# Dispatch logits of a soft mixture of experts: feature chunks of 96 and 96 against 128 and two halves of 64

**Trace summary.** How to read it: one execution, slowest core, us unless ns; L and a number is a source line. 1 busy time by engine, 2 the same in 40 slices (tenths; PEclk the granted TensorE clock), 3 DMA queues, 4 the chain that set the end, 5 groups by cost and what they waited for, 6 DMA issues and landing times.

```text
span 481.3 us, 10117 instructions; the slowest of 8 cores (476.4 to 481.3 us)
## 1 busy us (share of the span) xinstructions
PE 458.9 (95%) x3914; PEld 431.7 (90%) x3914; DVE 334.8 (70%) x883; ACT 233.4 (49%) x584; POOL 92.3 (19%) x110
## 2 busy tenths in 40 slices
PE   7899899999999999999998889899999997999997
PEld 7788899989999899899998869799999996999996
DVE  2696979888889798887955588765786656345221
ACT  1355576766847867587694454333433431433000
POOL 1250215104141051231510141401102102000000
PEclk9999999999999999999999999999999998999999
DMA  8610001805405032030198439999999999982011
GB/s 199 188 51 3 1 1 49 231 4 142 143 24 164 1 96 89 18 118 1 50 252 257 147 72 314 310 294 296 285 273 288 282 325 278 245 204 55 25 40 37
DMA packets 20615, 70.43 MB, mean 146 GB/s; under 512 B 2456, under 2 KB 13576, under 8 KB 16376
## 3 DMA queue, kind: packets, MB, share of 16 engines
q1 hardware_dynamic: 19320, 68.57, 50.3%
q10 hardware_dynamic: 1248, 1.22, 1.1%
HBM read 51.08 MB, written 6.08 MB: 119 GB/s over the span
## 4 chain that ended last, share of the span: by engine, by line
PE 62%; DMA 14%; DVE 12%; issue 5%; ACT 4%; POOL 2%; SPq 0%; DVEq 0%; ACTq 0%; POOLq 0%
DMA ein<-ys 12%; PE ps L1413 9%; PE ps L752 8%; PE ps L1319 7%; PE ps L813 7%; PE ps L1287 5%; PE ps L416 4%; PE ps L494 4%; PE ps L530 3%; PE ps L1300 3%; PE ps L787 2%; DMA posb<-in_pos 2%; PE ps L515 2%; PE ps L457 2%; ACT S L571 2%
## 5 line engine op out<-in xcount | busy, mean ns | idle before, releaser
L1331 ACT ACTIVATE hid<-ps,b1T 128x128 f32<-128x128 f32 x192 | 53.1, 375 | 89.4 <-PE ps L1319 47.6
L1319 PE MATMUL ps<-wbuf,hid 128*128 128x192 f32 x384 | 65.4, 327 | 0.8 <-DVE ys L1379 0.8
L571 ACT ACTIVATE S<-S,mn 99x99 f32<-99x99 f32 x192 | 61.8, 409 | 8.8 <-DVE mn L667 8.8
L1319 PEld LDWEIGHTS ps<-wbuf,hid 128*128 128x128 f32 x384 | 62.0, 190 | 1.2 <-issue 1.0
L1287 PE MATMUL ps<-xs,wbuf 128*128 128x128 f32 x384 | 50.6, 282 | 2.1 <-issue 2.1
L1287 PEld LDWEIGHTS ps<-xs,wbuf 128*128 128x128 f32 x384 | 46.5, 194 | 4.7 <-issue 2.6
L1132 POOL TENSOR_TENSOR Td<-LT,tok_bc 128x396 f32<-128x396 f32 x32 | 33.5, 1077 | 89.1 <-ACT tok_bc L833 89.1
L1368 DVE TENSOR_SCALAR xs<-ps,gT,bT 128x128 f32<-128x128 f32 x96 | 32.1, 402 | 25.9 <-PE ps L1269 25.9
L813 PE MATMUL ps<-xn,E 99*128 99x193 f32 x256 | 47.7, 329 | 1.9 <-ACT E L847 1.2
L752 PE MATMUL ps<-xn2T,phiT 96*128 96x198 f32 x256 | 47.0, 334 | 1.3 <-ACT xn2T L538 0.6
L752 PEld LDWEIGHTS ps<-xn2T,phiT 96*128 96x128 f32 x256 | 42.4, 190 | 2.7 <-ACT xn2T L538 2.3
(11 more groups left out here) (127 smaller groups left out, 788.8 us busy)
## 6 DMA issues: line engine op xcount, KB each, us to landing
wbuf<-in_w SPq DMA_DIRECT2D x32, 1152.0 KB, 15.1
ein<-xs SPq DMA_DIRECT2D x32, 192.0 KB, 2.9
combine_scratch<-Td SPq DMA_DIRECT2D x6, 792.0 KB, 5.1
ein<-ys SPq DMA_DIRECT2D x24, 193.0 KB, 15.9
wbuf<-in_xT SPq DMA_DIRECT2D x7, 594.0 KB, 8.9
wbuf<-combine_scratch SPq DMA_DIRECT2D x4, 792.0 KB, 17.9
LT<-combine_scratch SPq DMA_DIRECT2D x2, 792.0 KB, 20.4
cys<-ys SPq DMA_DIRECT2D x8, 193.0 KB, 12.9
```

The costliest lines, as they stand in the source:

```text
L571: p = act.activation(s, s, ACT.Exp, bias=mn[:, t, n:n + 1], scale=-1.0)
L1319: mm = pe.matmul(ps[:, out_bank(p), u * EMB:(u + 1) * EMB], hid[p % 2][:, u, c, :], ew2[p % NW][:, u, c, :], start=(c == 0), stop=(c == HC ...
L1331: g = act.activation(hid[p % 2][:, u, m, :], ps[:, hidden_bank(p, u), m * 128:(m + 1) * 128], ACT.Gelu, bias=b1T[:, m, 2 * p + u:2 * p + u ...
```

**Timings so far.**

| what | value |
|---|---|
| median of 3 runs | 482.64 us (481.61 to 483.73) |
| profiled execution, span of the slowest core | 481.3 us |
| spans of the 8 cores | 476.4 to 481.3 us |
| PE (matmul) busy | 458.9 us, 95% |
| DVE busy | 334.8 us, 70% |
| ACT busy | 233.4 us, 49% |
| POOL busy | 92.3 us, 19% |
| chain that ended last | PE 62%, DMA 14%, DVE 12%, issue 5%, ACT 4% |

**Task.**

```python
phi_n = phi * rsqrt(sum(square(phi), axis=0, keepdims=True) + EPS_NORM)
logits = einsum('bmd,npd->bmnp', x, phi_n)          # 198 tokens x 1024 slots, over 192 features
D = softmax(logits, axis=1)                         # over the tokens: dispatch
C = softmax(logits.reshape(bsz, m, n * p), axis=-1) # over the slots: combine
Xs = einsum('bmd,bmnp->bnpd', x, D)
hdn = layernorm(Xs) * ln_g + ln_b
hdn = gelu(einsum('bnpd,ndh->bnph', hdn, w1) + b1)
Ys = einsum('bnph,nhd->bnpd', hdn, w2) + b2
Y = einsum('bsd,bms->bmd', Ys, C)
```

**Modification.** The chunks of features become 0 to 127 and 64 to 191, both 128 rows high. They overlap by 64 features, so that features 0 to 63 lie in the lower half of the first, and 128 to 191 in the upper half of the second. A step makes four slot tiles in two banks. The tiles of its first bank take the whole first chunk and the upper half of the second; those of the second bank take the whole second chunk and the lower half of the first. The products over 64 features are issued in turn for the two banks, on different rows of the array. The turn of the normed tokens makes 128 rows for each chunk. The logits' banks and the orders of all three engines change.

```diff
-        phiT = sbp(phase_a, "phiT", [FC, 2, SJ, 128])
+        phiT = sbp(phase_a, "phiT", [128, 2, SJ, 128])
...
-        xn2T = sbp(phase_a, "xn2T", [FC, 2, TOK])
+        xn2T = sbp(phase_a, "xn2T", [128, 2, TOK])
...
+            def turn_wide(pe, i, src, bank, ready, done):
+
+                pe.wait_ge(ready, i + 1)
+                for t in range(2):
+                    for c in range(2):
+                        mm = pe.transpose(ps[:, bank, c * TOK + t * TT:c * TOK + (t + 1) * TT],
+                                          src[0:TT, t, c * REST:c * REST + 128], ident[0:TT, 0:TT])
+                mm.then_inc(done, 1)
...
-            return k if i == B - 1 else (6, 7, 5, 3)[k]
+            return k if i == B - 1 else (6, 7, 3, 4)[k]
...
-                if k == 3 and i < LAST:
+                if k == 2 and i < LAST:
 
                     pe.wait_ge(S_masked, (i + 2) * GROUPS * 2)
-                for j in (2 * k, 2 * k + 1):
-                    for c in range(2):
-                        mm = pe.matmul(ps[:, logits_bank(i, k), (j % 2) * TOK:(j % 2 + 1) * TOK], phiT[:, c, j, :],
-                                       xn2T[:, c, :], start=(c == 0), stop=(c == 1))
-                mm.then_inc(LT_ready, 1)
+
+
+                for u in range(2):
+                    for b in range(2):
+                        pe.matmul(ps[:, logits_bank(i, k + b), u * TOK:(u + 1) * TOK], phiT[:, b, 2 * (k + b) + u, :],
+                                  xn2T[:, b, :], start=(u == 0), stop=False)
+                for u in range(2):
+                    for b in range(2):
+                        half = slice((1 - b) * REST, (2 - b) * REST)
+                        mm = pe.matmul(ps[:, logits_bank(i, k + b), u * TOK:(u + 1) * TOK],
+                                       phiT[half, 1 - b, 2 * (k + b) + u, :], xn2T[half, 1 - b, :],
+                                       start=False, stop=(u == 1))
+                        if u == 1:
+                            mm.then_inc(LT_ready, 1)
...
-        PE_ORDER = ["a.s0", "a.v", "n.x3", "a.s1", "e.embed0", "e.embed1", "m.turn2", "a.s2", "m.l0", "m.l1", "m.l2",
-                    "a.p0", "e.turn1", "m.l3", "e.q0", "e.q1", "e.q2", "a.p1", "m.dturn", "a.w0", "a.p2", "m.tokmax",
-                    "m.x0", "a.w1", "m.x1", "m.spread", "a.proj", "m.x2"]
-        ACT_ORDER = ["a.s0", "m.turn2", "a.s1", "m.l0", "m.l1", "m.l2", "a.p0", "e.turn1", "m.l3", "a.s2", "a.p1",
-                     "m.dturn", "a.p2", "e.qk", "m.spread", "m.x0", "m.x1", "m.x2", "e.v", "m.combine", "m.x3"]
-        DVE_ORDER = ["a.s0", "n.x3", "a.s1", "m.norm2", "e.embed", "a.s2", "e.norm1", "m.slot0", "m.slot1", "m.shift1",
-                     "m.slot2", "m.shift2", "e.spread0", "e.spread1", "m.tokpart", "a.weigh0", "m.tokmax", "a.weigh1",
-                     "m.x0", "e.k", "a.proj", "m.x1", "m.x2"]
+        PE_ORDER = ["a.s0", "a.v", "n.x3", "a.s1", "e.embed0", "e.embed1", "m.turn2", "a.s2", "m.l0", "a.p0", "m.l2",
+                    "e.turn1", "a.p1", "e.q0", "e.q1", "e.q2", "a.w0", "m.dturn", "a.p2", "m.tokmax", "m.x0", "a.w1",
+                    "m.spread", "m.x1", "a.proj", "m.x2"]
+        ACT_ORDER = ["a.s0", "m.turn2", "a.s1", "m.l1", "m.l0", "a.p0", "m.l2", "m.l3", "e.turn1", "a.p1", "a.s2",
+                     "m.dturn", "a.p2", "e.qk", "m.spread", "m.x0", "m.x1", "m.combine", "m.x2", "e.v", "m.x3"]
+        DVE_ORDER = ["a.s0", "n.x3", "m.norm2", "a.s1", "e.embed", "a.s2", "m.slot0", "e.norm1", "m.slot1", "m.slot2",
+                     "m.shift1", "m.shift2", "e.spread0", "e.spread1", "m.tokpart", "a.weigh0", "m.tokmax",
+                     "a.weigh1", "m.x0", "e.k", "m.x1", "a.proj", "m.x2"]
...
-                    wait_past(pe, LT_copied, 4 * (i - 1) + 3)
...
-                    pe_att.turn(pe, i - 1, xn2(i - 1), 5, xn2_ready, xn2T_ready)
+                    pe_att.turn_wide(pe, i - 1, xn2(i - 1), 5, xn2_ready, xn2T_ready)
...
+    phi = np.asarray(inputs['L0_ffn_phi']).reshape(groups // 2, per_group, 2, npx, emb).transpose(
+        4, 0, 2, 3, 1).reshape(emb, groups, ROWS)
...
+        'phiT': np.stack([phi[0:ROWS], phi[emb - ROWS:]], axis=1),
```

More of the change, by code:

```diff
@@ L144, in vit_tower @@
         PT = sbp(phase_a, "PT", [TT, 3, HEADS, TT])
-        phiT = sbp(phase_a, "phiT", [FC, 2, SJ, 128])
+        phiT = sbp(phase_a, "phiT", [128, 2, SJ, 128])
         rest_sign = sbp(phase_a, "rest_sign", [128, 1])
-        phisum = sbp(phase_a, "phisum", [FC, 2, NPX])
-        phirs = sbp(phase_a, "phirs", [FC, 2, NPX])
+        phisum = sbp(phase_a, "phisum", [128, 2, NPX])
+        phirs = sbp(phase_a, "phirs", [128, 2, NPX])
         parity = sbp(phase_a, "parity", [128, 1])
@@ L177, in xn2 @@
             return xn2_all[:, 2 * (i % 2):2 * (i % 2) + 2, :]
-        xn2T = sbp(phase_a, "xn2T", [FC, 2, TOK])
+        xn2T = sbp(phase_a, "xn2T", [128, 2, TOK])
         slot_max = sbp(phase_a, "slot_max", [128, SJ])
-        E = sbp(phase_a, "E", [TT, 2, SLOTS])
+        E = sbp(phase_a, "E", [128, 2, SLOTS])
         rz = sbp(phase_a, "rz", [128, SJ])
@@ L207, in vit_tower @@
         phin_ready = sem("phin_ready")
-        phisq = E[0:FC, :, :].rearrange("p c (j q) -> p c j q", j=SJ)
+        phisq = E[:, :, :].rearrange("p c (j q) -> p c j q", j=SJ)
         posadd = xn1[:, :, :]
@@ L258, in setup_phi_pool @@
                                phisum[:, :, :].rearrange("f c p -> f (c p)"),
-                               minus_half[0:FC, :], ALU.pow).then_inc(phirs_ready, 1)
+                               minus_half[:, :], ALU.pow).then_inc(phirs_ready, 1)
         def setup_dve(dve):
@@ L296, in setup_phi_dve @@
                 v_ = phiT[:, c, :, :].rearrange("f j (p n) -> f j p n", p=NPX)
-                dve.tensor_tensor(v_, v_, phirs[:, c, :].unsqueeze(1).unsqueeze(3).broadcast_to([FC, SJ, NPX, GE]),
+                dve.tensor_tensor(v_, v_, phirs[:, c, :].unsqueeze(1).unsqueeze(3).broadcast_to([128, SJ, NPX, GE]),
                                   ALU.mult).then_inc(phin_ready, 1)
@@ L433, in qk @@
             @staticmethod
+            def turn_wide(pe, i, src, bank, ready, done):
[5 more added lines that the diff above has]
+                mm.then_inc(done, 1)
+            @staticmethod
             def qk(pe, i, j):
@@ L537, in turn @@
                 act.wait_ge(ready, i + 1)
-                act.activation(dst[0:FC, :, :], ps[0:FC, bank, 0:2 * TOK].rearrange("p (c t) -> p c t", c=2),
+                rows = dst.shape[0] // 32 * 32
+                act.activation(dst[0:rows, :, :], ps[0:rows, bank, 0:2 * TOK].rearrange("p (c t) -> p c t", c=2),
                                ACT.Copy).then_inc(done, 1)
@@ L813, in dispatch @@
                         mm = pe.matmul(ps[:, 6 + k % 2, (j % 2) * (EMB + 1):(j % 2 + 1) * (EMB + 1)],
-                                       E[:, t, j * 128:(j + 1) * 128], xn2(i)[:, t, :],
+                                       E[0:TT, t, j * 128:(j + 1) * 128], xn2(i)[:, t, :],
                                        start=(t == 0), stop=(t == 1))
@@ L846, in dispatch @@
                     act.wait_ge(TdT_ready, 2 * i + t + 1)
-                    act.activation(E[:, t, :], ps[0:TT, 4 + 2 * t:6 + 2 * t, :].rearrange("p k n -> p (k n)"),
+                    act.activation(E[0:TT, t, :], ps[0:TT, 4 + 2 * t:6 + 2 * t, :].rearrange("p k n -> p (k n)"),
                                    ACT.Exp).then_inc(E_ready, 1)
@@ L854, in last_dispatch @@
                 act.wait_ge(Xs_ready, LAST * 4)
-                act.activation(E[:, :, 2 * k * 128:2 * (k + 1) * 128],
+                act.activation(E[0:TT, :, 2 * k * 128:2 * (k + 1) * 128],
                                ps[0:TT, LAST_TURN_BANK[k], :].rearrange("p (t n) -> p t n", t=2),
@@ L958, in vit_tower @@
         PE_FIRST = ["e.embed0", "e.embed1", "a.s0", "a.v", "a.s1", "a.s2", "a.p0", "e.turn1", "a.p1", "e.q0", "e.q1",
-                    "a.w0", "e.q2", "a.p2", "a.w1", "a.proj"]
-        ACT_FIRST = ["a.s0", "a.s1", "a.p0", "a.v", "e.turn1", "a.p1", "a.s2", "a.p2", "e.qk", "e.v"]
-        DVE_FIRST = ["e.embed", "a.s0", "a.s1", "a.s2", "e.norm1", "e.phi", "a.weigh0", "e.spread0", "e.spread1",
+                    "e.q2", "a.w0", "a.p2", "a.w1", "a.proj"]
+        ACT_FIRST = ["a.s0", "a.s1", "a.p0", "a.v", "e.turn1", "a.p1", "a.s2", "e.qk", "a.p2", "e.v"]
@@ L962, in vit_tower @@
+        DVE_FIRST = ["e.embed", "a.s0", "a.s1", "a.s2", "e.norm1", "e.phi", "e.spread0", "e.spread1", "a.weigh0",
                      "a.weigh1", "e.k", "a.proj"]
[L963 to L971, removed]
+        PE_LAST = ["a.s0", "a.v", "n.x3", "a.s1", "m.turn2", "a.s2", "m.l0", "a.p0", "m.l2", "a.p1", "a.p2", "a.w0",
+                   "m.dturn", "a.w1", "m.x0", "a.proj", "m.x1", "m.x2", "m.x3", "z.turn2", "z.l0", "z.l2", "z.d0",
+                   "m.tokmax", "z.d1", "z.x0", "z.d2", "m.spread", "z.d3", "z.x1", "z.x2"]
@@ new lines, in vit_tower @@
```

(9 more changed lines are left out.)

**Predicted.** TensorE was taken to bound the kernel where the change acts. 482.6 us less 8.2 for six images and 1.3 for the last two, plus 1.3 for new waits, gave about 474.5 us, range 470.5 to 480.0.

**Effect.** The kernel now needs 1.0% less time.

The changed kernel takes 478.71 us (median of 4 runs, 478.26 to 479.42) beside 482.89 us for the kernel before: a ratio of 0.9898 between the runs, with a 95% interval of 0.9862 to 0.9934 (the two medians alone give 0.9913). It is faster by 4.2 us, half of the 8.2 us forecast, and inside the stated range. Medians and ratios here leave out slow runs, in which the cores of one die ran longer at a lower granted clock or which took over 1.5% more than the fastest run of their kernel.

A forecast was written before the change was run, and what follows sets the result against it.

The forecast's parts named there:

- 8.2 us forecast: Full images' stage: six of eight images, at 1.37 us of TensorE work each, take 8.2 us off the end.
- the stated range: Whole kernel: predicted time between 470.5 and 480.0 us, around 474.5 us.
- TensorE binds the images' stage: Between 60 and 210 us TensorE is busy 29.7 of every 30 us, so shortening its work shortens the stage.
- VectorE would not bind in its place: Same stage: VectorE, at 86% busy, leaves room for TensorE's shortening before it or a wait binds.
- the logits shrink by 11.0 us: Logits products on TensorE: from 47.0 to 36.0 us over eight images, 1.37 us per image.
- 0.53 of a whole one: Logits: price of a paired 64-row product, from 26.9 us against 50.6 us for 128-row products of the same width.
- new waits cost 1 to 1.5 us: Four slot tiles reach ScalarE at once and slack to VectorE shrinks: 1 to 1.5 us set against the gain.
- the last two images give 1.3 us: Last two images, a stage with waits: half of their 2.7 us of saved TensorE work counts, 1.3 us.
- Burst copies: Rival: bursts of logits copies delay the dispatch turn, about 2 us idle in eight turns; about 487 us, slower at 0.08.

**Why the prediction held in part.**

**Main cause.** The kernel is faster because pairs of 64-row products run side by side on TensorE, and by 4.2 us only because the arrangement that makes the pairs possible gives back more than half of that. With the halves put on the same rows, and all else as in the changed kernel, the half products took 25.7 us in place of 15.1 and the kernel 488.40 us in place of 478.71; the mean span of its eight cores was 482.70 in place of 474.15 us. So the pairs are worth some 9 to 10 us, and the new steps and orders without them cost 1.35% (ratio 1.0135, 1.0091 to 1.0179).

**That TensorE binds the images' stage** was right: its busy time stayed at 29.5 of 30 us, and the turn (one round of the order, per image) shrank from 31.3 to 30.8 us. That VectorE would not bind in its place held as well; one wait for it did arise.

**That the logits shrink by 11.0 us** was the first step that missed, in size: they shrank by 6.8 us, from 47.0 to 25.1 + 15.1 = 40.2. The forecast priced a half product at 0.53 of a whole one, a mean over the experts' blocks of 12 records, and put no price on going from one height to another. With whole and half products alternating twice as often in a step, the step took 2.81 us in place of 2.42: each change of height costs 0.2 us. The marginal cost of a half record, 0.085 us against 0.168, is even a little under the 0.53 assumed. What was left out is that the logits of an image now are four blocks of changing height, where they were two of one height. The Trainium skill, page "TensorEngine Tiling (Array Packing)", section "Key Properties", says that changing the tiling mode, and not just the tile, drains TensorE; the trace agrees in that each change cost 0.2 us, and that the weight loads stood idle for 0.23 us ahead of each block of halves.

**That new waits cost 1 to 1.5 us** was too low for the wait that came, and its place was not seen. VectorE's order now has the slot maxima ahead of the norm of the next image's tokens. The norm then ran beside GpSimd's shift (its subtraction of the slot maxima), took 1.85 us instead of 0.66, and TensorE waited 0.34 us for it in every turn, 2.0 us in six. With the norm put back first, it took 0.66 us, the wait was gone and the turn fell from 30.8 to 30.46 us. Against this an old wait of TensorE, 0.23 us in each turn for VectorE's copy of queries and keys (1.4 us in six), went with the new orders, so that the waits of the steady turns grew by 0.6 us in all. The Trainium skill, page "Advanced Engine Details and Errata", section "VectorE Performance Modes", says that GpSimd's instructions and VectorE's two-port ones block each other; the norm that ended 0.12 us behind the shift agrees with that. That the norm ran with two ports, no run here shows.

**That the last two images give 1.3 us** failed. From the sixth transpose of token maxima (one per image) to the experts' first product it was 55.6 to 56.8 us before and 55.9 to 59.6 us after. The coarser steps left no logits between the last two turns of probabilities, and TensorE idled 1.77 us there, and 2.8 us in place of 0.86 ahead of the experts. Behind these gaps the granted clock fell on some cores: the same 16 transposes took 3.73 us on core 1 and 1.99 us on core 0. With both gaps filled by products that nobody reads, the clock was 1.00 on all cores from 240 to 290 us, and the stretch from first scores to the experts was 255.1 us on every core, against 255.9 to 259.6. So the clock took 0.8 to 4.5 us of a core, 1.9 on the mean. The kernel before had such falls too (0.83 to 0.91 in a stretch between 260 and 290 us on five cores), and they are its longer times: 56.7 to 56.8 us on those five, 55.6 on the other three. At a steady clock the last images thus take 55.1 us against 55.6, a gain of 0.5 where 1.3 were counted.

**Burst copies** that hold up the dispatch turn, the way in which it might have ended slower, did not occur: no wait of TensorE for the shifted logits shows in the steady turn.

**The sum, closed.** At a steady clock the stretch from first scores to the experts is 259.4 us before (on three cores) and 255.1 after (with the gaps filled), 4.3 less. The logits gave 6.8 us and the old wait 1.4; the norm's wait took 2.0, and the gaps of the last images, by their own length, some 1.2 (0.5 us gained of the 1.7 by which their logits shrank). That makes 5.0; where the other 0.7 went is not accounted for. The clock then cost the changed kernel 1.9 us on the mean of its cores and the kernel before 0.8, so that the mean of the stretch fell by 3.2 us (260.2 to 257.0), and that of the whole span by 3.3 (477.47 to 474.15). The 4.2 us of the slowest core agree with that within their interval (3.2 to 6.7 us by the ratios), but its profiles do not show it: the stretch of the slowest core was 259.4 us before and 259.6 after, and the difference lay in the first scores and in the experts. With both gaps filled and the norm first, the stretch was 253.1 us on every core, 6.3 under the kernel before at a steady clock. The mean span then fell by 7.3 us (477.68 to 470.38), and the ratio of the slowest core's times was 0.9823 (0.9714 to 0.9933). That this comes near the forecast net gain of 8.2 us is in part luck: the logits were put 4.2 us too high, 2.7 us were set against them for new waits and for the last images, and some of the 7.3 us is the clock that the kernel before loses too.

What stays open: why the first inputs arrive up to 4 us apart on the cores in some executions, and why TensorE stands idle for up to 2.1 us at about 400 us, in the experts' stage, on some cores. On core 0 of the kernel before, the slowest, it was 2.1 us, and that core took 194.2 us from the experts' first product to TensorE's last, where the other seven took 189.2 to 191.1. Neither was tried. They move the slowest core, so that the time of the kernel with both gaps filled (478.92 us) does not show what its images' stage does.

**What to carry to other kernels.**

Half-height products side by side took half of a whole one's time here (0.085 us a record against 0.168), plus about 0.2 us at each change of height: make the blocks long, and count the changes before and after. When a step is made coarser, look at what it used to stand between, above all near the end of a stage, where a gap of TensorE cost its own length and then, on some cores, the clock behind it. On several cores read a stage between two events of the same core, as the slowest core's time mixes it with the arrival of inputs and the experts' stage.

**What the hardware showed that was not expected.**

A norm of 0.37 us per half took up to 1.57 us beside a GpSimd operation on other tiles. The same idle time of 1.77 us lowered the granted clock between 240 and 260 us on cores 1, 2, 5 and 6 (0.83 to 0.91) and left it at 1.00 on cores 0, 3, 4 and 7; what decides between them was not found. With only the first gap filled, the clock behind the second one was 0.83 on six cores and 0.91 on one, lower than without any filling (0.83 on one, 0.91 on six). Shorter idle times were no guard either: the kernel before, whose longest wait of TensorE between 240 and 283 us is 1.2 us, has 0.83 to 0.91 in a stretch of the last images on five cores.
